# Softplus in a selective-scan kernel: the lower bound goes through two PSUM banks instead of an SBUF buffer

## The edit

ACT writes the lower bound in two activations of 512 columns, one into each of the two `side_ps` banks, instead of one activation of 1024 columns into SBUF. DVE takes it in two maxima of 512 columns with one operand from PSUM, gives each bank back after its half, then waits for both and signals `log_ready` from a small copy. The banks get four more uses in each body (`low00`, `low01`, `low10`, `low11`), and in layer 1 the expert blocks of units 24 and 29 are issued by PE after the spread of B instead of before it.

```diff
--- before.py
+++ after.py
@@ -213,7 +213,7 @@
         lo_ready = sem("lo_ready")
         rows_ready = sem("rows_ready")
         abs_exp, low_ln, high_ln = sem("abs_exp"), sem("low_ln"), sem("high_ln")
-        shifted, low_ready, log_ready, dt_ready = sem("shifted"), sem("low_ready"), sem("log_ready"), sem("dt_ready")
+        shifted, log_ready, dt_ready = sem("shifted"), sem("log_ready"), sem("dt_ready")
         u_ready, u_rest = sem("u_ready"), sem("u_rest")
         back_step1, back_done = sem("back_step1"), sem("back_done")
         back_act = sem("back_act")
@@ -235,9 +235,10 @@
         AT = [{n: k for k, n, _ in FRONT[f] + BACK[f]} for f in range(2)]
 
         AFTER_B = [{0, 1, 2, 3, 4, 13, 15, 17, 19, 21, 23, 25}, {0, 1, 3, 8, 14, 15, 16, 17, 22, 23}]
-        BLOCKS_AFTER_B = {14, 15, 20, 21, 22}
+        BLOCKS_AFTER_B = {14, 15, 20, 21, 22, 24, 29}
         FIRST_LOGITS, FFN_AT = 11, (12, 2)
 
+        S_SP = ((22, 26), (21, 26))
         FFN = [(FFN_AT[0] + 2 * j, f"score{j}", 0) for j in range(TILES)] \
             + [(FFN_AT[0] + 2 * j + 1, f"turn{j}", 1) for j in range(TILES)] \
             + [(FFN_AT[0] + 2 * j + 2, f"values{j}", 1) for j in range(TILES)]
@@ -261,7 +262,8 @@
                 F = [v for v in F if v[1] != "logits"] + [(FIRST_LOGITS, n, j) for k, n, j in F if n == "logits"]
             U = [(k, 0, n, j) for k, n, j in (BLOCK if layer_at(like) == 1 else [])] \
                 + [(k, 1, n, j) for k, n, j in (BACK[plan(like)] if b is not None else [])] + [(k, 2, n, j) for k, n, j in F] \
-                + [(k, 3 if n[:4] == "scor" else 4, n, j) for k, n, j in (FFN if f == 0 else [])]
+                + [(k, 3 if n[:4] == "scor" else 4, n, j) for k, n, j in (FFN if f == 0 else [])] \
+                + [(S_SP[f][c] + 2, 5, f"low{c}{t}", t) for c in range(CH) for t in range(2) if f is not None]
 
             return [(n, j) for k, _, n, j in sorted(U, key=lambda v: (v[0], v[1]))]
 
@@ -445,7 +447,7 @@
         E_LOAD, E_MEAN, E_RSTD, E_SHIFT, E_NORM = 25, 28, 29, 30, (31, UNITS)
         S_GATE, S_SILU_X = (7, 2), (13, 12)
         S_SILU_Z, S_MUL, S_ADD = (13, 19), 21, (10, 22)
-        S_REST, S_SP, S_U = (19, 23), ((22, 26), (21, 26)), (28, 28)
+        S_REST, S_U = (19, 23), (28, 28)
         MID, LOW, S_LOW = (0, 2 * NS), (2 * NS, 4 * NS), (22, 26)
 
         def sp_front(sp, B, layer, s, g, q, k):
@@ -651,12 +653,14 @@
                 act.activation(proj_rows[0:r + 2 * NS, cols], bank[0:r + 2 * NS, :], ACT.Copy).then_inc(rows_ready, 1)
                 act.activation(parts[q][r:r + 2 * NS, cols], bank[r:r + 2 * NS, :], ACT.Copy).then_inc(done, 1)
 
-        def act_low(act, layer, g, k):
+        def act_low(act, B, layer, g, k):
             for c in range(CH):
                 n = CH * g + c + 1
                 if k == S_SP[layer][c] + 2:
                     act.wait_ge(shifted, n)
-                    act.activation(sp_a[c], sp_t, ACT.Exp, scale=-GAMMA).then_inc(low_ready, 1)
+                    for t in range(2):
+                        bank, written = fill(act, B, f"low{c}{t}")
+                        act.activation(bank[:, :], sp_t[:, t * HALF:(t + 1) * HALF], ACT.Exp, scale=-GAMMA).then_inc(written, 1)
 
         def act_silu(act, g, like, k):
             f = plan(like)
@@ -818,8 +822,14 @@
             for c in range(CH):
                 if k == S_SP[layer][c] + 3:
                     dve.wait_ge(high_ln, CH * g + c + 1)
-                    dve.wait_ge(low_ready, CH * g + c + 1)
-                    dve.scalar_tensor_tensor(sp_e[c], sp_e[c], -LN_ERROR, sp_a[c], ALU.add, ALU.max).then_inc(log_ready, 1)
+                    for t in range(2):
+                        cols = slice(t * HALF, (t + 1) * HALF)
+                        bank, done = take(dve, B, f"low{c}{t}")
+                        i = dve.scalar_tensor_tensor(sp_e[c][:, cols], sp_e[c][:, cols], -LN_ERROR, bank[:, :], ALU.add, ALU.max)
+                        i.then_inc(done, 1)
+                    taken(dve, B, f"low{c}0")
+                    taken(dve, B, f"low{c}1")
+                    dve.tensor_copy(idle[:, 1:2], idle[:, 0:1]).then_inc(log_ready, 1)
                 if layer == 1 and k == S_SP[layer][c] + 5:
                     dve.wait_ge(dt_ready, CH * g + c + 1)
                     dve.tensor_scalar(dt[q][:, c, :], dt[q][:, c, :], 1e-4, 10.0, ALU.max, ALU.min).then_inc(clipped, 1)
@@ -1308,7 +1318,7 @@
                         act_norm(act, layer, s, g + 1, UNITS)
                     act_core(act, g, k, like % 2, like)
                     if like + 1 < 2 * SEQS:
-                        act_low(act, layer_at(like + 1), g + 1, k)
+                        act_low(act, (g, like), layer_at(like + 1), g + 1, k)
 
             over_bodies(act, body)
```

## The program it belongs to

```python
# layer 0
dt = jnp.einsum('blr,ir->bli', dt_low, dt_proj_w) + dt_proj_b
dt = jax.nn.softplus(dt)
A = -jnp.exp(A_log)
def step(h, inp):
    x_t, dt_t, B_t, C_t = inp
    dA = jnp.exp(dt_t[:, :, None] * A[None])
    h = h * dA + dt_t[:, :, None] * B_t[:, None, :] * x_t[:, :, None]
    y = jnp.einsum('bin,bn->bi', h, C_t)
    return (h, y)
# layer 1
delta = jnp.clip(jax.nn.softplus(xl @ W_delta.T + b_delta), 0.0001, 10.0)
# then the same kind of scan with delta in place of dt
```

## The kernel as it stood

| | us |
|---|---|
| device time, median of 3 runs | 2313.67 |
| device time of the profiled execution | 2313.18 |
| its span in the profile | 2311.3 |
| DVE busy | 2047.5 (89%) |
| PE busy | 1905.5 (82%) |
| POOL busy | 1763.6 (76%) |
| ACT busy | 1527.2 (66%) |

### One profiled run, no edit

The page is one execution under the profiler, slowest core; times in us unless marked ns, Lnnn a source line. Parts: engine busy times, 40 slices in busy tenths (PEclk is TensorE's granted clock), DMA queues, the critical chain, the costliest instruction groups (busy, mean ns, idle before and its releaser), DMA issues.

```text
span 2311.3 us, 34384 instructions
## 1 busy us (share of the span) xinstructions
PE 1905.5 (82%) x10872; PEld 1383.9 (60%) x10872; DVE 2047.5 (89%) x1868; ACT 1527.2 (66%) x3026; POOL 1763.6 (76%) x836
## 2 busy tenths in 40 slices
PE   6687888878787888877699897987979989898785
PEld 3454655655565655555376675765767667676664
DVE  3499999999999899998898999998999999998994
ACT  4657574765757575664758768686686876868553
POOL 0469787886969778788967968878687786877864
PEclk9898998989899898989799898998989989899797
DMA  1344444444444444444456656665666665666673
GB/s 45 123 150 148 164 158 148 161 160 155 157 165 155 156 157 155 157 149 160 168 196 231 217 202 218 218 222 191 211 214 215 222 212 194 225 211 215 209 249 100
DMA packets 193981, 414.05 MB, mean 179 GB/s; under 512 B 21312, under 2 KB 105600, under 8 KB 193792
## 3 DMA queue, kind: packets, MB, share of 16 engines
q1 hardware_dynamic: 187744, 402.46, 50.9%
q0 software_dynamic: 4096, 8.40, 1.2%
q10 hardware_dynamic: 1952, 0.87, 0.1%
HBM read 387.14 MB, written 24.51 MB: 178 GB/s over the span
## 4 chain that ended last, share of the span: by engine, by line
PE 37%; issue 20%; POOL 20%; DVE 12%; ACT 9%; DMA 1%; ACTq 0%; POOLq 0%; DVEq 0%; SPq 0%
POOL weighted L993 11%; PE y_ps L938 8%; PE side_ps L493 7%; DVE hs L986 4%; DVE b_ps L971 4%; PE b_ps L920 4%; PE side_ps L392 3%; PE side_ps L500 3%; PE side_ps L382 2%; POOL dt L1034 2%; PE side_ps L1061 1%; PE side_ps L538 1%; PE side_ps L525 1%; POOL u L1025 1%; PE side_ps L561 1%
## 5 line engine op out<-in xcount | busy, mean ns | idle before, releaser
L993 POOL TENSOR_TENSOR weighted<-hs,c_sb 128x1024 f32<-128x1024 f32 x512 | 1235.7, 2418 | 417.6 <-DVE hs L986 342.5
L986 DVE TENSOR_TENSOR_SCAN hs<-decay,b_ps 128x1024 f32<-128x1024 f32 x480 | 1095.9, 2283 | 21.1 <-DVE b_ps L971 0.5
L971 DVE TENSOR_TENSOR b_ps<-u,b_ps 128x1024 f32<-128x1024 f32 x480 | 582.1, 1213 | 94.1 <-PE b_ps L920 60.8
L938 PE MATMUL y_ps<-ident,weighted 128*128 128x128 f32 x4096 | 602.7, 296 | 18.7 <-POOL weighted L993 17.1
L938 PEld LDWEIGHTS y_ps<-ident,weighted 128*128 128x128 f32 x4096 | 532.8, 155 | 101.9 <-POOL weighted L993 29.2
L954 ACT ACTIVATE decay<-dt,A 128x1024 f32<-128x1024 f32 x480 | 548.0, 1145 | 39.0 <-DVE hs L986 36.7
L920 PE MATMUL b_ps<-parts,spread 96*128 96x512 bf16 x960 | 316.6, 414 | 132.3 <-DVE hs L986 121.6
L493 PE MATMUL side_ps<-xnT,conv_mm 128*128 128x512 f32 x512 | 238.8, 610 | 1.5 <-ACT xl L606 0.8
L920 PEld LDWEIGHTS b_ps<-parts,spread 96*128 96x128 bf16 x960 | 85.0, 103 | 227.9 <-DVE hs L986 128.2
L493 PEld LDWEIGHTS side_ps<-xnT,conv_mm 128*128 128x128 f32 x512 | 96.2, 196 | 104.2 <-issue 97.9
L392 PE MATMUL side_ps<-block_xT,expert 128*128 128x128 f32 x960 | 145.7, 301 | 13.0 <-ACT block_y L406 12.4
(11 more groups left out here) (174 smaller groups left out, 2955.5 us busy)
## 6 DMA issues: line engine op xcount, KB each, us to landing
c_sb<-bc_rows SPq DMA_DIRECT2D x512, 512.0 KB, 3.8
expert<-in_experts SPq DMA_DIRECT2D x120, 578.0 KB, 3.9
decay<-bc_rows SPq DMA_DIRECT2D x32, 512.0 KB, 4.8
block_x<-sorted_x SPq DMA_DIRECT2D x120, 64.0 KB, 3.2
sorted_y<-block_y SPq DMA_DIRECT2D x120, 64.0 KB, 2.0
x_tok<-in_x SPq DMA_DIRECT2D x8, 512.0 KB, 4.5
x_back<-in_x SPq DMA_DIRECT2D x8, 512.0 KB, 5.3
x<-x_back SPq DMA_DIRECT2D x8, 512.0 KB, 3.2
```

The source lines that it names most:

```text
L938: mm = pe.matmul(y_ps[:, cols], weighted[third(kr)][:, cols], ident[:, :], is_transpose=True, start=(layer == 1 and n == 0 and j % 4 == 0) ...
L971: dve.tensor_tensor(b_ps[k % 2][:, :], u[:, c, :], b_ps[k % 2][:, :], ALU.mult).then_inc(inject_ready, 1)
L986: dve.tensor_tensor_scan(hs[third(k)][:, :], decay[k % 4][:, :], b_ps[k % 2][:, :], 0.0, ALU.mult, ALU.add)\
L993: pool.tensor_tensor(weighted[third(k)][:, :], hs[third(k)][:, :], c_sb[k % 4][:, :], ALU.mult)\
```

## On the chip

New time over old: 1.0142, so slower.

The changed kernel took 2344.22 us, the median of 4 runs (2340.41 to 2349.33), against 2312.64 us for the kernel before (4 runs): ratio 1.0142, 95% interval 1.0125 to 1.016. That is 32 us slower, outside the range of the prediction and on the side of its strongest rival.

The account below looks back on a forecast made before the run. The scan loop was taken to set the pace, with DVE busy 89% of the span and its time counting nearly one to one. 2314 - 25 saved on DVE + 14 for PE's waits = 2303 us, range 2283 to 2323.

Parts of the forecast that it names:

- strongest rival: PE's queue behind held banks costs 2 us at each of 24 places, 48 us against 25, giving 2337 us; slower: 0.24.
- DVE's side: Maxima of 76.0 us replaced by 64 halves (43.6 us), copies (4.8 us) and waits (3 us): 25 us saved on DVE.
- 14 us come back: PE waiting for held banks: 0.6 us at 16 first halves, 0.5 us at layer 1's 8 second halves, none in layer 0's.
- The chain: PE's work behind layer 1's first half, from expert matmuls to spread of B: 4.5 us, against 3.2 us covering DVE.
- The average: 0.6 us at each of the 16 first halves, because a wait already there before is not new.

## Afterwards

### Why the prediction was wrong

**What moved the time.** The main cause of the 32 us is that the two PSUM banks stay taken from ACT's write until DVE's maximum, and PE, which runs its program in order, stops at the next user of a bank and comes late with the spread of B that the scan loop needs. Waits of PE that end in the maximum went from none to 74.8 us, and DVE's wait for the spread from 60.8 to 127.4 us. With the cheaper maximum but no side bank claimed (DVE's halves read a PSUM buffer that DVE held anyway, and the lower bound was left out) the kernel took 2293.22 us, against 2311.44 us for the kernel before. So the two parts are a gain of 18 us and a cost of about 50 us. With only the two expert blocks of layer 1 moved behind the spread it took 2312.43 us, so the new order is not the cause. With the banks claimed in the same way but the lower bound kept in SBUF, DVE's wait for the spread still rose to 107.9 us, so the claim is enough to make PE late; that kernel took 2409.73 us, but 57 us of its loss are busy time of DVE, whose halves were dearer there.

**DVE's side: right in kind.** The forecast was that 64 half maxima at 0.68 us, the copies and their waits would replace 76.0 us and save 25 us on the path. The halves took 679 ns each, busy time in maxima and copies fell by 30 us, and 18 us of it reached the end when this part stood alone. That part delivered 7 us less than forecast: of the seven second halves of layer 0, for example, each gained 1.6 us at its place, and when they alone were changed (2310.29 us against 2311.15) DVE gave back 8.2 of the 11.2 us in the next bodies, where it waited 3.8 us longer for PE's y and 2.6 us longer for the spread.

**The step that failed: "14 us come back".** The prediction put 0.6 us at each of the 16 first channel halves and 0.5 us at the 8 second halves of layer 1 for PE waiting on a held bank. They were too small, and that is where the forecast went wrong. An interval here is the time from the start of one scan to the next. Against the kernel that has only the cheaper maximum, the intervals between scans are longer by 25.1 us at the first halves of layer 0 (seven bodies, 3.6 us each), by 11.7 us at the first halves of layer 1 (1.7 us each) and by 7.1 us at its second halves (1.0 us each), which is 44 of the 47 us by which the sums of all intervals differ. The second halves of layer 0, where no side work follows, cost nothing (-1.8 us), as forecast. The places were right, the price was about three and a half times too low (some 50 us for 14), for three reasons:

- *The clock.* The chain was added up from durations at the granted clock of 1.00. In layer 0 PE stands still for some 3.7 us and resumes at the full clock. In one such body PE resumes at 734.2 us, and the granted clock falls to 0.50 only 1.5 us later, for 3.4 us; what runs then is slow: transposes 1.92 us for 1.04, a score 1.81 us for 1.12. With 259 zero matmuls put into the idle stretches the clock stayed at 1.00 in all 21 intervals behind them, and the kernel took 2315.83 us in place of 2344.22; the same matmuls in the kernel without the hold gained nothing (2313.22 us against 2311.15). So about 27 of the 50 us are the slow work behind the idle stretch, and the rest is the hold's own lateness. In layer 0 the interval in question was 3.91 us before, 5.06 to 5.18 us with the hold and PE kept busy (1.2 us more, close to the 1.3 us that the prediction's own chain gave on paper), and 6.57 to 8.27 us in the changed kernel. In layer 1 the first-half interval, 3.50 us before, is 6.43 to 6.49 us in the three bodies in which the clock stayed at 1.00, just as with PE kept busy, and 8.07 to 9.73 us in the four in which it fell. The Trainium skill ("TensorE: Matmul & The Clock Gate", section "HAM oscillation — how this bites in real kernels") describes waits between groups of matmuls that make the next group start at half clock. The trace agrees that half clock follows such a wait (0.50 from 735.7 to 739.1 us), but not that the group starts with it: the granted clock was 1.00 for the first 1.5 us, from 734.2 to 735.7 us.
- *A piece of the chain left out.* The prediction put PE's queue behind the first half in layer 1 at 4.5 us. Between the second expert matmuls and the spread PE also has step-size matmuls to do (1.88 us). With the clock at 1.00 it took 5.9 us from the end of the first of DVE's two half maxima to the product with u (1562.3 to 1568.1), and 7.5 us where the clock fell as well (1856.7 to 1864.2). The timeline of the changed kernel, first a body at the full clock and then one in which it fell:

```profile
1561.60 1.27 DVE L828 SCALAR_TENSOR_TENSOR sp_e<-sp_e,side_ps 128x512 f32<-128x512 f32 x2
...
1565.72 1.88 PE L540 MATMUL side_ps<-xl,delta_w 128*128 128x512 f32 x4
...
1567.44 0.60 PE L930 MATMUL b_ps<-parts,spread 96*128 96x512 bf16 x2
...
1568.14 1.23 DVE L981 TENSOR_TENSOR b_ps<-u,b_ps 128x1024 f32<-128x1024 f32 x1 [2.82 <-PE b_ps L930]
```

```profile
1856.00 1.27 DVE L828 SCALAR_TENSOR_TENSOR sp_e<-sp_e,side_ps 128x512 f32<-128x512 f32 x2
...
1856.73 0.33 PE L380 MATMUL side_ps<-ident,block_x 128*128 128x128 f32 x1 [2.40 <-DVE sp_e L828]
...
1858.30 1.65 PE L948 MATMUL y_ps<-ident,weighted 128*128 128x128 f32 x8
...
1859.73 1.92 PE L394 MATMUL side_ps<-block_xT,expert 128*128 128x128 f32 x8
...
1861.44 2.21 PE L540 MATMUL side_ps<-xl,delta_w 128*128 128x512 f32 x4
...
1863.49 0.60 PE L930 MATMUL b_ps<-parts,spread 96*128 96x512 bf16 x2
...
1864.20 1.23 DVE L981 TENSOR_TENSOR b_ps<-u,b_ps 128x1024 f32<-128x1024 f32 x1 [4.47 <-PE b_ps L930]
```

- *The average.* The prediction lowered its own difference of 1.3 us (4.5 less 3.2) to 0.6 us because DVE was waiting for the spread there before. At the products behind the first halves it had not waited at all, in either layer (intervals of 3.91 and 3.50 us in all seven bodies), so nothing could be absorbed there. The wait of 0.99 us that layer 1 did have stood one product earlier, ahead of the maximum. It went away there: against the kernel with only the cheaper maximum the two neighbouring intervals are 2.8 us shorter together, which is why the 4.3 us at the place itself (on average) are 1.7 us net.

**The rival.** The strongest way to end slower was given as 2 us at each of 24 places, 48 us against 25 saved. The cost came out at about 50 us, spread unevenly, and the gain at 18. The mechanism is the one it named, but that 48 comes so close to 50 is partly luck: 27 of the 50 us came through the clock, which it didn't mention. It was rated too low, at a chance of 0.24 for every slower outcome together.

**What stays open.** The interval of unit 2 in layer 1 grew by 6.6 us in seven bodies, of which 2.5 us are there with the cheaper maximum and no bank claimed; no run isolates it. Profiled runs of identical bodies differ by up to 5 us over seven bodies, so sums of intervals this small carry little. Why the low clock followed the stop in four of the seven first halves of layer 1 and not in the other three stays open too. Another amount of filling wasn't tried.

### What to carry to other kernels

A buffer that two engines pass on in a fixed order is not free space: before a third user is put in, follow the next user of that buffer down its engine's program to the first thing that the bottleneck needs, and add up everything between, at the clock that PE may have after standing still. In this kernel one such stop of about 3.7 us cost 3.6 us at each place in layer 0, where the chain on paper was only 1.3 us too long. Where the stops of PE stayed, 259 zero matmuls in them gave back 27 us here; in the kernel without the stops the same matmuls gave nothing.

### What the runs showed of the hardware

The gain of the PSUM operand is a wait that goes away. A half maximum takes 0.69 us with one operand in PSUM (686 ns) and also with both in SBUF (688 ns) as long as POOL is idle. With both operands in SBUF a whole maximum took 1.23 us in the prologue (the work ahead of the first scan), where POOL was idle, and up to 3.36 us in the loop (medians 1.96 and 2.55 us for the two channel halves). In the timeline of the kernel before:

```profile
479.94 2.35 POOL L1025 TENSOR_TENSOR u<-dt,xl 128x1024 f32<-128x1024 f32 x1
...
480.18 3.19 DVE L822 SCALAR_TENSOR_TENSOR sum_tok<-sum_tok,xn 128x1024 f32<-128x1024 f32 x1
...
482.25 5.74 POOL L993 TENSOR_TENSOR weighted<-hs,c_sb 128x1024 f32<-128x1024 f32 x2
```

DVE's instruction starts at 480.18, but ends 1.08 us after POOL's running instruction does (482.29 to 483.37), and POOL's next pair takes 5.74 us, 1.0 us more than twice its usual 2.36. It looks as if each of the two engines waits until the other's instruction is over: DVE's 1.08 us behind POOL's end is a little less than the 1.23 us that the maximum takes alone. This would also explain why halves kept in SBUF were so dear in the kernel that claimed the banks without using them: a half took 2.1 us on average instead of 0.69 us, since a maximum cut in two meets POOL twice (64 halves 134.8 us, 32 whole ones 76.0 us). POOL's busy time fell by 26 us (1763.6 to 1737.5) both in the changed kernel and with the cheaper maximum alone. The Trainium skill ("SBUF — State Buffer", section "Who interferes with whom") says that a DVE instruction with two SBUF inputs contends with a GpSimd instruction that reads SBUF, and calls the contention an exclusive lock; the rows above (3.19 us beside POOL, 1.23 us without) agree.
